# Products of small one-hots for the last walk of a graph network, with four-slot input rings

### Which function is being tuned?

```python
def gat_conv(x, W, att_src, att_dst, b, src, dst):      # H = 2 heads of C = 64
    h = (x @ W).reshape(n, H, C)
    s, d = concatenate([src, loops]), concatenate([dst, loops])
    e = leaky_relu(a_s[s] + a_d[d], 0.2)
    p = exp(e - segment_max(e, d)[d])
    alpha = p / (segment_sum(p, d)[d] + 1e-16)
    return segment_sum(h[s] * alpha[:, :, None], d).reshape(n, H * C) + b
out = gat_conv(h, W2, att_src2, att_dst2, b2, src, dst) + h @ Wsk2 + bsk2
x = layernorm(x + out)
```

### Which lines change?

The 256-column one-hot of a step is no longer made by comparison in the walk. `edge_shares` makes two 16-column one-hots for every step (`high` and `low`, bf16) on VectorE, and GpSimd multiplies them out, six steps (1536 columns) in one operation. GpSimd also weighs the gathered rows, in front of the product that needs them. The rings of `hs` and `ss` have four slots in place of six and lie mostly in tables that are no longer needed, `u` has one slot in place of two, and SyncE's order of `load` and `close` is turned. In `edge_shares` the spread uses one 12-column matmul for three 4-column ones, and VectorE adds the three parts.

```diff
+                link(dve.tensor_copy(krel_i[:, :], on_dst.krel[:, :]))
+                link(dve.tensor_scalar(low_i[:, :], krel_i[:, :], 2 * (PART - 1), None, ALU.bitwise_and))
+                link(dve.tensor_copy(krel_low[:, :], low_i[:, :]))
+                link(dve.tensor_tensor(krel_high[:, :], on_dst.krel[:, :], krel_low[:, :], ALU.subtract))
+                for to, of, first in ((high, krel_high, keep.node_of[:, 0:TILE:PART]), (low, krel_low, keep.node_of[:, 0:PART])):
+                    dve.tensor_tensor(to[:, :, :], first.unsqueeze(1).broadcast_to([P, STEPS, PART]),
+                                      of[:, :].unsqueeze(2).broadcast_to([P, STEPS, PART]), ALU.is_equal)
...
-LAST_TURN = 12
+LAST_TURN, FED_LAST = 12, 4
...
             def _(pool):
-                for i in range(STEPS):
-                    if i % STEPB == 0:
-                        pool.wait_ge(steps_done, i + STEPB)
-                    ins = pool.tensor_scalar(hot[:, i // STEPB % HOTS, i % STEPB, :], keep.node_of[:, :], e.krel[:, i:i + 1], None,
-                                             ALU.is_equal)
-                    if i % STEPB == STEPB - 1:
-                        ins.then_inc(hot_ready, 1)
+                weighted = 0
+                for b in range(BATCHES):
+                    steps = slice(b * STEPB, (b + 1) * STEPB)
+                    while weighted < J and weighted <= steps.stop - 1:
+                        cols = slice(weighted, weighted + 4)
+                        pool.tensor_tensor(
+                            rows[:, cols, 0:D].rearrange("p k (h d) -> p k h d", h=GAT_HEADS),
+                            rows[:, cols, 0:D].rearrange("p k (h d) -> p k h d", h=GAT_HEADS),
+                            share[:, :, cols].rearrange("p h k -> p k h").unsqueeze(3).broadcast_to([P, 4, GAT_HEADS, GAT_D]),
+                            ALU.mult).then_inc(weighed, 1)
+                        weighted += 4
+                    pool.wait_ge(steps_done, (b + 1) * STEPB)
+                    pool.tensor_tensor(hot[:, b % HOTS, :, :].rearrange("p k (i j) -> p k i j", j=PART),
+                                       high[:, steps, :].unsqueeze(3).broadcast_to([P, STEPB, PART, PART]),
+                                       low[:, steps, :].unsqueeze(2).broadcast_to([P, STEPB, PART, PART]), ALU.mult).then_inc(hot_ready, 1)
...
                 def load(turn, s):
-                    upto(sp, owned, turn, s, SLOT)
-                    sp.dma_start(rows_of(hs, s), pair_rows(h4, turn, s)).then_inc(h_in[s % SLOT], 16)
-                    upto(sp, begun, turn, s, SLOT, 2)
-                    sp.dma_start(rows_of(ss, s), pair_rows(s4, turn, s)).then_inc(s_in[s % SLOT], 16)
+                    k = s % FED_LAST
+                    upto(sp, owned, turn, s, FED_LAST)
+                    sp.dma_start(rows_of(hs[k]), pair_rows(h4, turn, s)).then_inc(h_in[k], 16)
+                    upto(sp, begun, turn, s, FED_LAST, 2)
+                    sp.dma_start(rows_of(ss[k]), pair_rows(s4, turn, s)).then_inc(s_in[k], 16)
...
-                run(sp, (0, load), (4, close))
+                run(sp, (4, close), (0, load))
...
                 def begin(turn, s):
 
                     upto(act, added, turn, s, OPEN_BLOCKS)
-                    act.wait_ge(s_in[s % SLOT], (use_of(turn, s) + 1) * 16)
-                    act.activation(sums(s)[:, :, 0:ROW], ss[:, s % SLOT, :, :], ACT.Copy).then_inc(begun, 2)
+                    act.wait_ge(s_in[s % FED_LAST], (use_of(turn, s, FED_LAST) + 1) * 16)
+                    act.activation(sums(s)[:, :, 0:ROW], ss[s % FED_LAST], ACT.Copy).then_inc(begun, 2)
```

More of the change, by code:

```diff
@@ L2599, with edge_shares @@
 SHARES = 2 * GAT_HEADS
+PART = 16
+assert PART * PART == TILE
 SUMMED = D + GAT_HEADS
-def edge_shares(nc, keep, name, e, on_dst, krel_rows, h, a_nodes, values_edges, shares_edges, rows, share):
+def edge_shares(nc, keep, name, e, on_dst, krel_rows, h, a_nodes, values_edges, shares_edges, rows, share, last):
     values = 2 * GAT_HEADS
     of_column = (GAT_HEADS, GAT_HEADS + 1, 0, 1)
-    per_bank = 512 // values
+    per_bank = 512 // (3 * values) // SLICE * SLICE
+    full = -(-STEPS // per_bank)
@@ new lines, in edge_shares, with _, take @@
+    vals = last.enter_context(nc.sbuf_tensor(f"{name}_vals", [P, values, J], F32))
+    with Phase(nc, name + "g") as ph:
+        nodes = ph.sb("nodes", [EQ, 2, TILE, values])
+        parts, rest = ph.sb("parts", [P, STEPS, 2, 3, values], BF16), ph.sb("rest", [P, GAT_HEADS, STEPS])
+        krel = ph.sb("krel", [P, SLICES_IN, SLICE * P], BF16)
+        hot = ph.sb("hot", [P, 2, 2, SLICE * P], BF16)
+        found, turned = ph.sb("found", [P, values, STEPS]), ph.sb("turned", [P, values, len(STEP_BLOCKS), P])
+        ordered = ph.sb("ordered", [EQ, values, 2, P])
+        banks = ph.ps("banks", [P, 8, 512])
+        got = [ph.sem(f"got{n}") for n in range(7)]
+        landed, loaded, own_ready, node_ready, split, parts_ready = (
+            ph.sem(n) for n in ("landed", "loaded", "own_ready", "node_ready", "split", "parts_ready"))
+        krel_in, hot_ready, hot_used = [ph.sem(f"krel_in{n}") for n in range(SLICES_IN)], ph.sem("hot_ready"), ph.sem("hot_used")
+        found_ready, turn_ready, moved = (ph.sem(n) for n in ("found_ready", "turn_ready", "moved"))
+        summed, in_order, stored, vals_in = (ph.sem(n) for n in ("summed", "in_order", "stored", "vals_in"))
+        with nc.Block() as block:
+            @block.gpsimd
+            def _(pool):
+                for g in range(J // 4):
+                    for c in range(4 * g, 4 * g + 4):
+                        pool.indirect_dma_start(out=rows[:, c, :], out_offset=None, in_=h,
+                                                in_offset=bass.IndirectOffsetOnAxis(ap=on_dst.other_i[:, c:c + 1], axis=0))\
+                            .then_inc(got[g % 7], 16)
+                    if g >= 2:
+                        pool.wait_ge(got[(g - 2) % 7], 64 * ((g - 2) // 7 + 1))
+                for g in range(J // 4 - 2, J // 4):
+                    pool.wait_ge(got[g % 7], 64 * (g // 7 + 1))
+                pool.sem_inc(landed, 1)
+            @block.sync
+            def _(sp):
+                sp.dma_start(nodes[:, :, :, :], a_nodes.rearrange("(q h n) a -> q h n a", q=EQ, h=2)).then_inc(loaded, 16)
+                for n in range(slices):
+                    if n >= SLICES_IN:
+                        sp.wait_ge(hot_ready, 2 * (n - SLICES_IN + 1))
+                    sp.dma_start(krel[:, n % SLICES_IN, :],
+                                 krel_rows[n * SLICE:(n + 1) * SLICE, :].rearrange("s e -> (s e)").partition_broadcast(P))\
+                        .then_inc(krel_in[n % SLICES_IN], 16)
+                sp.wait_ge(in_order, 2)
+                sp.dma_start(values_edges.rearrange("a (q r) -> q a r", q=EQ), ordered[:, :, :, :].rearrange("q a h r -> q a (h r)"))\
+                    .then_inc(stored, 16)
+                sp.wait_ge(stored, 16)
+                sp.dma_start(vals[:, :, :], values_edges.rearrange("a (p j) -> p a j", p=P)).then_inc(vals_in, 16)
+                sp.wait_ge(vals_in, 16)
+            @block.vector
+            def _(dve):
+                link = linked(dve, split)
+                dve.wait_ge(loaded, 16)
+                own, to_others = nodes[:, :, :, 0:GAT_HEADS], nodes[:, :, :, GAT_HEADS:values]
+                link(dve.tensor_tensor(own, own, to_others, ALU.add))
+                link(dve.scalar_tensor_tensor(own, own, SLOPE, own, ALU.mult, ALU.max))
+                dve.sem_inc(own_ready, 1)
+                for turn in range(2):
+                    dve.wait_ge(node_ready, turn + 1)
+                    for half in range(2):
+                        of = banks[:, 4 + 2 * half:6 + 2 * half, 0:STEPS]
+                        to = [parts[:, :, half, part, 2 * turn:2 * turn + 2].rearrange("p s a -> p a s") for part in range(3)]
+                        link(dve.tensor_copy(to[0], of))
+                        link(dve.tensor_tensor(rest[:, :, :], of, to[0], ALU.subtract))
+                        link(dve.tensor_copy(to[1], rest[:, :, :]))
+                        link(dve.tensor_tensor(rest[:, :, :], rest[:, :, :], to[1], ALU.subtract))
+                        link(dve.tensor_copy(to[2], rest[:, :, :]))
+                    dve.sem_inc(parts_ready, 1)
+                def take(b):
+                    first, n = b * per_bank, min(per_bank, STEPS - b * per_bank)
+                    of = banks[:, b % 8, 0:n * 3 * values].rearrange("p (s i a) -> p i a s", i=3, a=values)
+                    to = found[:, :, first:first + n]
+                    link(dve.tensor_copy(to, of[:, 0]))
+                    link(dve.tensor_tensor(to, to, of[:, 1], ALU.add))
+                    dve.tensor_tensor(to, to, of[:, 2], ALU.add).then_inc(found_ready, 1)
+                taken = 0
+                for n in range(slices):
+                    dve.wait_ge(krel_in[n % SLICES_IN], 16 * (n // SLICES_IN + 1))
```

(184 more changed lines are left out.)

188 lines of the change are left out of this document (2 added, 186 removed).

### What does the profiler show before the change?

The page is one execution under the profiler, slowest core; times in us unless marked ns, Lnnn a source line. Parts: engine busy times, 40 slices in busy tenths (PEclk is TensorE's granted clock), DMA queues, the critical chain, the costliest instruction groups (busy, mean ns, idle before and its releaser), DMA issues. The chain is left out here.

```text
span 5302.9 us, 99133 instructions
## 1 busy us (share of the span) xinstructions
PE 3404.8 (64%) x22729; PEld 2512.8 (47%) x22730; DVE 3401.7 (64%) x12744; ACT 2338.0 (44%) x6751; POOL 3517.1 (66%) x4335
## 2 busy tenths in 40 slices
PE   0027677577768869996959999962000899561566
PEld 0027665576766534441216666742000777450465
DVE  6984466544448857667848888863260888641776
ACT  0015466576657734442327888840000444200466
POOL 3870288676745567763748888867576555574999
PEclk9999899899989989998979999975555999855788
DMA  2123466598989862210113344435111999451576
GB/s 76 39 72 108 136 208 206 168 268 239 263 217 288 266 245 52 52 44 18 38 51 125 137 143 141 139 109 140 36 41 38 297 294 292 148 146 42 172 223 200
DMA packets 593091, 784.80 MB, mean 148 GB/s; under 512 B 138946, under 2 KB 362870, under 8 KB 592330
## 3 DMA queue, kind: packets, MB, share of 16 engines
q1 hardware_dynamic: 431734, 533.20, 32.5%
q0 software_dynamic: 62848, 112.43, 8.9%
q10 hardware_dynamic: 98328, 137.22, 7.1%
HBM read 470.23 MB, written 317.95 MB: 149 GB/s over the span
## 5 line engine op out<-in xcount | busy, mean ns | idle before, releaser
L2868 POOL TENSOR_SCALAR n_hot<-node_of,d_krel 128x256 f32<-128x256 f32 x396 | 381.1, 986 | 66.0 <-ACTq L2924 66.0
L1330 ACT ACTIVATE n_r<-n_r,n_shift,n_rstd 128x128 f32<-128x128 f32 x784 | 321.6, 480 | 79.2 <-POOL n_shift L1321 73.2
L1045 PE MATMUL e_bank<-x_rows,e_hot 128*128 x1584 | 196.6, 282 | 234.4 <-DVE e_hot L1018 185.8
L1001 POOL DMA_INDIRECT x_rows<-x,d_other_i x196 | 260.0, 1326 | 117.3 <-issue 58.2
L2896 PE MATMUL n_bank<-h_rows,n_hot 128*128 x1584 | 239.8, 320 | 144.8 <-POOL n_hot L2868 144.5
L684 POOL DMA_INDIRECT agg<-e_msg,e_put_i x196 | 195.0, 995 | 164.6 <-DVEq L713 113.3
L2896 PEld LDWEIGHTS n_bank<-h_rows,n_hot 128*128 128x128 f32 x1584 | 227.4, 231 | 157.9 <-issue 157.9
L1045 PEld LDWEIGHTS e_bank<-x_rows,e_hot 128*128 128x128 f32 x1584 | 184.3, 191 | 247.0 <-issue 247.0
L1330 ACT ACTIVATE n_o<-n_y_ps,n_shift,n_rstd 128x128 f32<-128x128 f32 x784 | 292.7, 453 | 11.1 <-POOL n_shift L1617 10.9
L615 POOL DMA_INDIRECT agg_dst<-e_rows,e_put_i x196 | 195.2, 996 | 101.9 <-issue 59.4
L2503 POOL TENSOR_TENSOR n_u<-n_u 128x512 f32<-128x512 f32 x98 | 124.5, 1271 | 205.3 <-DVE n_u L2450 205.3
(11 more groups left out here) (518 smaller groups left out, 11704.2 us busy)
## 6 DMA issues: line engine op xcount, KB each, us to landing
n_ag<-agg_dst SPq DMA_DIRECT2D x196, 264.0 KB
n_hs<-h SPq DMA_DIRECT2D x196, 264.0 KB
n_xs<-x SPq DMA_DIRECT2D x196, 256.0 KB, 4.3
agg_dst<-e_ev SPq DMA_DIRECT2D x196, 132.0 KB
y<-n_o ACTq DMA_DIRECT2D x98, 264.0 KB, 2.9
e1a_fed<-y SPq DMA_DIRECT2D x196, 132.0 KB
m<-e1a_ev SPq DMA_DIRECT2D x196, 132.0 KB
e1b_fed<-m SPq DMA_DIRECT2D x196, 132.0 KB
```

Source lines behind the costliest of these rows:

```text
L1001: pool.indirect_dma_start(out=rows[:, c, 0:fetched], out_offset=None, in_=table, in_offset=bass.IndirectOffsetOnAxis(ap=e.other_i[:, c:c + ...
L1045: ins = pe.matmul(bank[:, bass.ds(to + h * width, summed)], hot[:, s, k, h * P:(h + 1) * P], flat_rows[:, bass.ds(row, summed)], start=Fal ...
L1330: ins = act.activation(out[:, g, 0:D], r[:, g, :], ACT.Identity, bias=shift[:, g:g + 1], scale=rstd[:, g:g + 1])
L2868: ins = pool.tensor_scalar(hot[:, i // STEPB % HOTS, i % STEPB, :], keep.node_of[:, :], e.krel[:, i:i + 1], None, ALU.is_equal)
```

### What were the times without the change?

| what | value |
|---|---|
| median of 3 runs | 5308.77 us (5308.75 to 5313.18) |
| profiled execution: time, span | 5304.65 us, 5302.9 us |
| busy over the span | GpSimd 66%, TensorE 64%, VectorE 64%, ScalarE 44% |
| last gather of h rows issued | 4842.85 us |
| softmax output ready, shares turned back in PSUM | 4895.5 us, 4904.3 us |
| last walk | 4906.1 us to the end |
| 49 weighings of rows by VectorE | 4906.10 us, for 29.59 us |
| in 5100 to 5200 us: busy | GpSimd 100.0, VectorE 73.0, TensorE 66.6, ScalarE 66.5 us |
| in 5100 to 5200 us: granted clock, transfers | 0.86, 225 GB/s |
| issue to landing of 256 KB loads elsewhere | 2.7 us (`n_xt`), 4.3 us (`n_xs`) |

### Faster or slower?

The kernel now needs 4.9% more time.

The changed kernel takes 5565.95 us (median of 8 runs, 5561.72 to 5571.39) against 5308.6 us before: a ratio of 1.0488, 95% interval 1.0476 to 1.0499. The profiled execution has a span of 5567.4 us against 5302.9 us, 264.5 us more.

A forecast was written before the change was run, and what follows sets the result against it. The last walk was taken as bound by GpSimd's one-hots and a 3.59 us VectorE-ScalarE ring, which the landing of ss would lengthen to 6.7 us. Sum: 5309 + 290 - 20 = 5580 us, range 5480 to 5670.

The forecast's parts named there:

- a ring of 3.59 us a block: Last walk: VectorE's scale, ScalarE's root and begin, and VectorE's add wait in a closed ring; faster GpSimd alone brings nothing.
- the landing adds 3.1 us a block: Last walk: with four slots the landing of ss joins the ring, 6.7 us a block for 3.6, 290 us over 94 blocks.
- the start gains near 20 us: Ahead of the last walk: VectorE's 29.6 us of weighing saved, 8 us more for two 6336-column comparisons; net near 20 us.
- the spread is hidden behind the gather: The spread, ahead of the last walk: claimed hidden behind the gather, with no term of its own in the sum.
- a product of 1536 columns takes 3.5 to 3.8 us: GpSimd in the last walk: estimated from 1.27 us for 512 columns, below the 5.3 us of six comparisons.
- with `ss` in time the kernel would take about 5288 us: Strongest way to a faster kernel: ss lands early; GpSimd's first half, then the 3.6 us ring, sets pace; chance faster 0.11.
- landings of 2.3 to 4.1 us give 5480 to 5670 us: Range of the total time, from how long ss takes to land in the last walk; 3.1 us was assumed.

### Why was the prediction right, and where it was off?

The main cause of the slowdown is the landing of `ss`, which the four-slot rings put inside a closed ring of waits, as both loads of a block are issued only after the newest `weigh`. With only the rings cut to four slots and SyncE's order turned, the kernel before took 5553.7 us (+246 us); with `ss` asked for ahead of the newest weighing and `hs` two iterations later, the changed kernel took 5314.6 us (-251 us). Issuing `ss` in front of `hs` instead of behind it took 54 us out of the time.

*That VectorE and ScalarE already turned in a ring of 3.59 us a block, as tight as GpSimd's comparisons, so that a faster GpSimd would bring nothing there.* Held in the main. With `ss` asked for ahead, GpSimd was busy for 196 us in 330 us of the walk in place of all of it, and the time did not go below that of before. The chain that ended last before the change had been all GpSimd; the sign of a second limit stood in the waits of the same stretch (4950 to 5290 us; total, times, longest):

```profile
DVE n_rstd L2998 <- ACT n_root L2940: 91.6, 95, 2.3
...
DVE n_u L2968 <- SPq L2917: 0.7, 2, 0.3
```

VectorE waited for ScalarE's root in nearly every block, and for finished sums for only 0.7 us in all. "Nothing" is a little too strong: 0.29 us of each block before was the small two-input operation that forms the shift of the normalisation, twice its undisturbed 145 ns. Where it was undisturbed in the kernel with `ss` asked for ahead, a block took 3.40 us. As an estimate from these rows, a faster GpSimd that left that operation alone would have brought up to 0.18 us a block, 18 us in all; no such kernel was run.

*That the landing adds 3.1 us a block, 6.7 us in place of 3.6, and 290 us in all.* The mechanism held, and the size nearly: from issue to copy the median was 3.07 us, undisturbed blocks took 6.26 to 6.37 us, 6.5 us on average over 98 blocks, and from the first weighing to the end there were 278 us more. The 278 us flatter the forecast. About 15 us of them are that small operation, held up by GpSimd (43.5 us in 98 calls in place of 28.5 us), a term that the sum did not have; the landing's own part is some 263 us. It was smaller than 290 us mainly because `hs` was issued 0.18 us after `weigh` and not 0.39 us, and because the way from the copy to the end of the next `weigh` took 2.46 us in the blocks looked at and not 2.64 us. That 3.1 us was allowed for a landing behind `hs` and 2.7 us for a load alone was right in direction: with `ss` in front the median fell from 3.07 to 2.89 us.

*That the start gains near 20 us: 29.6 us of weighing gone, 8 us of comparisons added.* The first weighing of a block started 13.7 us sooner, or 18 us once 4.3 us by which this execution was late at the softmax output are taken off. Nothing ties those 4.3 us to the change: with `ss` issued in front of `hs`, and the same code up to there, the output was ready at 4895.1 us, against 4895.5 us before. From that output to the walk's start the stretch grew by 10.4 us and not 8 us (10.6 to 21.0 us), because one of the two comparisons took 10.78 us, not the 7.6 us of the rate assumed; the other took 6.75 us. The turned shares were ready to be taken from 4907.8 us on and VectorE came to them at 4919.1 us.

*That the spread is hidden behind the gather.* Held: from the issue of the last gather to the softmax output there were 52.7 us before and 52.6 us after.

*That a product of 1536 columns takes 3.5 to 3.8 us.* Missed: 2.77 us. GpSimd is 182.6 us busy with them. It changed nothing in the result, as GpSimd was no longer what the walk waited for.

*That with `ss` in time the kernel would take about 5288 us.* Missed by 27 us: 5314.6 us measured. The first weighing came 15.9 us sooner there and not 20 us, and the walk from it on took 383.9 us in place of 358.4 us. What the sum left out is that GpSimd's products hold up VectorE's one small two-input operation in the ring: its 98 calls took 56.2 us in place of 28.5 us. All 47 of its calls over 0.2 us ended with the end of an operation of GpSimd, and without it a block took 3.27 us, against 3.29 us before. That is read from the traces; no kernel without the delay was run.

*That landings of 2.3 to 4.1 us give 5480 to 5670 us.* The upper end follows. The lower does not: 0.8 us less over 94 blocks is 75 us, so 5505 us. The measured 5566 us lies inside either way.

The total came out 14 us under the forecast of 5580 us. The walk took 12 us less than forecast (278 and not 290 us), and the start gave 6 us less. That these are so small is partly luck, as the landing was some 27 us too dear in the sum and the held-up operation, 15 us, was missing from it. The figures are read from one execution of each kernel, whose spans differ by 264.5 us, where the medians differ by 257.4 us; that is another 7 us.

### What carries over to other kernels?

A ring of buffers is not only memory: its depth says how many iterations a load is issued ahead, and the consumer to count from is the earliest one. Here `hs` is read in the iteration of the block and `ss` three to four iterations earlier, so one depth, and one wait in front of both loads, fits only the first; giving each input its own wait and its own lag recovered 251 us without a byte of memory. Before moving work off an engine that is busy all the time, look for waits between the other engines that return to themselves: walk once round that ring, and add each new wait to it at its full latency, times the number of turns.

### What did the runs show of the hardware beyond that?

With GpSimd's product cut into six of 256 columns, its two-input operations took 0.61 us (products) and 1.05 us (weighings) and stood back to back in long rows. VectorE's small operation with two SBUF inputs mostly got its turn at the end of the one that was running, or of the next (42 of its 45 calls over 0.2 us). But three times it got none until GpSimd paused: 15.56 us, past 23 operations, then 10.42 us and 6.67 us. What sets these three apart is not shown. So shorter operations made most of the waits shorter and a few much longer: the mean over all 98 calls was 641 ns, against 574 ns with products of 2.77 us.

The reverse stands in the trace of the kernel before, where GpSimd's first comparison took 26.7 us while VectorE ran its 49 two-input weighings. GpSimd's one-input comparisons were gentler: without any pause for 371 us, and 0.9 us long, they delayed the same small VectorE operation to 300 ns in the median and 557 ns at most, from some 145 ns undisturbed.

The trace of the changed kernel shows the two comparisons that make the small one-hots, equal in columns and types:

```profile
4901.76 10.78 DVE L2807 TENSOR_TENSOR e_high<-node_of,e4s_krel_high 128x6336 bf16<-128x6336 f32 x1
...
4912.45 6.75 DVE L2807 TENSOR_TENSOR e_low<-node_of,e4s_krel_low 128x6336 bf16<-128x6336 f32 x1
```

The first reads its 16 numbers at a stride of 16 elements and takes 1.70 ns a column, the second reads them side by side and takes 1.07 ns. That the stride is the reason was not tested.
